# Storing a layer's spectra in eight transfers of 32 rows, and loading the first stage's transform constant and weight tile first

**Profiler page.** How to read it: one execution, slowest core, us unless ns; L and a number is a source line. 1 busy time by engine, 2 the same in 40 slices (tenths; PEclk the granted TensorE clock), 3 DMA queues, 4 the chain that set the end, 5 groups by cost and what they waited for, 6 DMA issues and landing times. The chain is left out here.

```text
span 965.0 us, 27107 instructions
## 1 busy us (share of the span) xinstructions
PE 783.1 (81%) x10775; PEld 654.0 (68%) x10775; DVE 599.2 (62%) x1112; ACT 517.2 (54%) x868; POOL 122.3 (13%) x120
## 2 busy tenths in 40 slices
PE   5999997872599565787599999985888488979998
PEld 5999996762488443666444444434777488979997
DVE  2454454775847599588777777676666677742222
ACT  0132236863453272565379999004887657765564
POOL 0000000100010054255202222000000100001110
PEclk9999998996899889799799999997999789999999
DMA  6399868542000100000000000004000448831222
GB/s 279 150 373 336 316 203 227 141 98 73 3 1 0 32 9 0 2 0 0 0 2 1 1 1 1 1 1 105 1 0 0 87 89 177 178 81 44 100 106 99
DMA packets 44553, 80.08 MB, mean 83 GB/s; under 512 B 19130, under 2 KB 37568, under 8 KB 40656
## 3 DMA queue, kind: packets, MB, share of 16 engines
q1 hardware_dynamic: 27856, 62.48, 22.7%
q10 hardware_dynamic: 16640, 16.78, 5.1%
HBM read 50.74 MB, written 27.92 MB: 82 GB/s over the span
## 5 line engine op out<-in xcount | busy, mean ns | idle before, releaser
L1473 DVE SCALAR_TENSOR_TENSOR X<-bank,c_power,X 32x512 f32 x128 | 96.8, 757 | 36.4 <-PE bank L1423 32.8
L925 DVE TENSOR_TENSOR X<-X,bank 128x512 f32 x64 | 43.6, 682 | 92.3 <-PE bank L911 92.3
L1616 PE MATMUL bank<-m_xp,m_kf 128*32 128x64 f32 x2048 | 81.6, 246 | 21.9 <-DVE m_xp L1551 10.4
L1616 PEld LDWEIGHTS bank<-m_xp,m_kf 128*32 128x32 f32 x2048 | 80.6, 171 | 23.2 <-issue 23.1
L429 ACT COPY ks_spec<-bank 128x512 f32<-128x512 f32 x64 | 34.3, 589 | 104.1 <-PE bank L357 101.3
L411 DVE COPY ks_rows<-bank 128x512 f32<-128x512 f32 x64 | 41.2, 686 | 72.5 <-PE bank L342 72.5
L215 DVE BATCH_NORM_STATS2 bn<-X 128x6 f32 x128 | 83.1, 683 | 2.9 <-POOL X L1213 1.6
L342 PE MATMUL bank<-ks_fw,ks_src 64*128 64x64 f32 x1024 | 68.7, 298 | 11.4 <-DMA ks_src<-in_L_conv_weights 11.4
L1379 ACT ACTIVATE c_r<-X,c_nrm 32x1024 f32 (+1 forms) x56 | 75.2, 1343 | 2.4 <-DVE c_nrm L1447 1.1
L342 PEld LDWEIGHTS bank<-ks_fw,ks_src 64*128 64x128 f32 x1024 | 68.1, 215 | 11.4 <-issue 11.4
L357 PE MATMUL bank<-ks_fh,ks_rows 64*128 64x128 f32 (+1 forms) x1152 | 72.6, 281 | 0.2 <-ACT ks_spec L429 0.2
(11 more groups left out here) (189 smaller groups left out, 1854.1 us busy)
## 6 DMA issues: line engine op xcount, KB each, us to landing
ks_src<-in_L_conv_weights SPq DMA_DIRECT2D x8, 2048.0 KB, 8.2
kf<-ks_spec ACTq DMA_DIRECT2D x16, 1024.0 KB, 8.7
m_kf<-kf SPq DMA_DIRECT2D x32, 512.0 KB, 8.0
X<-in_x SPq DMA_DIRECT2D x4, 2048.0 KB, 13.7
out_y<-X SPq DMA_DIRECT2D x16, 512.0 KB, 2.6
l_wb<-in_L_conv_weights_r SPq DMA_DIRECT2D x4, 512.0 KB, 11.0
l_wb<-in_L_conv_weights_i SPq DMA_DIRECT2D x4, 512.0 KB, 13.7
xf<-f_xm SPq DMA_DIRECT2D x4, 448.0 KB
```

The costliest lines, as they stand in the source:

```text
L925: dve.tensor_tensor(x, x, ps[4 + c % 4][:], ALU.add).then_inc(added, 1)
L1473: dve.scalar_tensor_tensor(x, of.rearrange("p (y x) -> p y x", x=HN), filt.power[at, 2:3], x, ALU.mult, ALU.add).then_inc(added, 1)
L1616: last = pe.matmul(ps[4 * half + m // 8][at:at + C, m % 8 * N:(m % 8 + 1) * N], kf[p][:, j, :, H * half + m], xp[half][:, j, m].rearrange( ...
```

**Old kernel.**

| what | value |
|---|---|
| median of 3 runs | 964.11 us |
| the profiled execution's own time | 966.74 us |
| its span in the profile | 965.0 us |
| TensorE matmuls busy | 783.1 us (81%) |
| VectorE busy | 599.2 us (62%) |
| ScalarE busy | 517.2 us (54%) |
| TensorE's wait for the first weight tile, from the span's start | 11.4 us |
| TensorE's wait for the loads that follow the last store | 17.4 us |

**Computes.**

```python
x = x + _L0_conv_ref(_gn(x), L0_conv_weights_r, L0_conv_weights_i)
x = x + _L1_conv_ref(_gn(x), L1_conv_gain)
x = x + _L2_conv_ref(_gn(x), L2_conv_weight)
x = x + _L3_conv_ref(_gn(x), L3_conv_weights)
```

```python
def _L0_conv_ref(x, weights_r, weights_i):      # K2 = 8, MODES_T = 16, BAND_START = 50
    w = (weights_r + 1j * weights_i).astype(jnp.complex64)
    x_ft = jnp.fft.rfft2(x)
    mix = lambda xs, ws: jnp.einsum('bixy,ioxy->boxy', xs, ws)
    out_ft = out_ft.at[:, :, :K2, :MODES_T].set(mix(x_ft[:, :, :K2, :MODES_T], w[0]))
    ...
    return jnp.fft.irfft2(out_ft, s=(Nx, Nt))

def _L3_conv_ref(x, weights):                   # weights (32, 32, 64, 64)
    x_f = jnp.fft.rfft2(x)
    k_f = jnp.fft.rfft2(weights)
    return jnp.fft.irfft2(jnp.einsum('bchw,ochw->bohw', x_f, k_f), s=(H, W))
```

**Patch.** The store of a group's spectra becomes eight transfers of 32 rows in place of two of 128, with the semaphore counts to match. In the first stage the order of the loads is changed, the transform constant has a semaphore of its own, and each weight tile is loaded in two halves that TensorE waits for one by one.

```diff
@@ kernel_spectra_stage
-    const, loaded = pr.sem("ks_const"), [pr.sem(f"ks_load{p}") for p in range(2)]
+    const, first, loaded = pr.sem("ks_const"), pr.sem("ks_first"), [[pr.sem(f"ks_load{p}{g}") for g in range(2)] for p in range(2)]
...
-                for t, n in ((pr.ident, "ident"), (pr.pair, "pair"), (fw, "ks_fw"), (fh, "ks_fh"), (fh0, "ks_fh0")):
+                sp.dma_start(fw[:], pr.ins["ks_fw"]).then_inc(first, 16)
+
+                def load(n, p):
+                    for g in range(2):
+                        at = slice(g * PIX // 2, (g + 1) * PIX // 2)
+                        sp.dma_start(src[p][:].rearrange("p c m x -> p (c m x)")[:, at],
+                                     pr.ins["L3_conv_weights"][n][:, at]).then_inc(loaded[p][g], 16)
+
+                load(0, 0)
+                for t, n in ((fh, "ks_fh"), (fh0, "ks_fh0"), (pr.ident, "ident"), (pr.pair, "pair")):
                     sp.dma_start(t[:], pr.ins[n]).then_inc(const, 16)
-
-                def load(n, p):
-                    sp.dma_start(src[p][:].rearrange("p c m x -> p (c m x)"), pr.ins["L3_conv_weights"][n]
-                                 ).then_inc(loaded[p], 16)
-
-                for p in range(2):
-                    load(p, p)
+                load(1, 1)
@@ TensorE
-                    if m == 0:
-                        pe.wait_ge(loaded[p], 16 * nth + 16)
                     for g in range(2):
+                        if m == 0:
+                            pe.wait_ge(loaded[p][g], 16 * nth + 16)
...
-                pe.wait_ge(const, 16 * 5)
+                pe.wait_ge(first, 16)
                 for m in range(2):
                     transform_rows(0, 0, m, 0)
+                pe.wait_ge(const, 16 * 4)
@@ l0_forward_stage
                     for part in range(2):
-                        sp.dma_start(pr.xf[q, part].rearrange("c (s k) n -> s c (k n)", s=4),
-                                     xm[q % 2][:, part].rearrange("p s k r b -> p (s k r b)")
-                                     ).then_inc(moved[q % 2], 16)
-                    sp.wait_ge(moved[q % 2], 32 * (q // 2) + 32)
+                        for k in range(4):
+                            sp.dma_start(pr.xf[q, part, :, S * k:S * k + S].rearrange("c k n -> c (k n)"),
+                                         xm[q % 2][k * C:(k + 1) * C, part].rearrange("p s k r b -> p (s k r b)")
+                                         ).then_inc(moved[q % 2], 16)
+                    sp.wait_ge(moved[q % 2], 128 * (q // 2) + 128)
...
-                        act.wait_ge(moved[q % 2], 32 * (q // 2))
+                        act.wait_ge(moved[q % 2], 128 * (q // 2))
```

**Predicted.** The prediction took TensorE idling for a DMA at the first weight tile and at the last spectra store as the limit. It summed 4 + 7 = 11 us, forecasting 953 us, range 949 to 958.

**Effect.** New time over old: 0.9835, so faster.

The kernel after the change takes 949.91 us, the median of 4 runs (948.1 to 953.08), against 964.12 us before. The ratio is 0.9835, with a 95% interval of 0.9808 to 0.9862. By the ratio the change saves 15.9 us (964.12 x 0.0165), and its interval is 13.3 to 18.5 us; the two medians differ by 14.2 us. The forecast was 11 us and 953 us, in a range that began at 949 us. By the ratio the time is 948.2 us, just under the range, and its interval (945.6 to 950.8 us) takes in 949 us. So what the measurement rules out is the forecast saving of 11 us.

What follows compares the result with a forecast made beforehand.

Steps and rivals of the forecast that it cites:

- the earlier groups' stores are off the path: First layer's forward stage: stores of the groups before the last were taken to add nothing to the time.
- The last store's own term: End of first layer's forward stage: last store to reads takes 7 us in place of 14.3, moving the mixing 7 us.
- a cap that costs little: End of the forward block: vector and scalar engines' last copies, ending near 223 us, limit the store's gain only a little.
- Four of sixteen DMA engines: Last store before the change: DMA share 0.23, about 4 of 16 engines; 32-row transfers should spread over all.
- The start: 4 us forecast: First stage: constant and half tile issued first, so TensorE starts near 7.2 us, not 11.40; 4 us shift to stage's end.
- The fear: First matmuls: if their slow phase ends at a fixed time, only 2 us of the 4 remain, time about 955 us.

Runs made afterwards that it cites:

- the other six kernels: The six follow-up kernels: start alone, stores alone, earlier groups' stores only, eight 128-row transfers, load order alone, last group's store only; ratios 0.9933, 0.9914, 0.9935, 0.9999, last two unrated.

**Why the prediction was right in direction and too small.**

The forecast was 11 us less: 4 us from the start of the first stage and 7 us from the last store of the first layer's spectra. The change saved 15.9 us by the ratio.

**The main cause of the gain is the store of the first layer's spectra.** With eight transfers of 32 rows the last store took 5.2 us from issue to the reads in place of 14.3 us, and it no longer waited behind earlier ones. With the stores changed alone, the mixing's first matmul came at 225.2 us in place of 235.1 us, and the time fell by a ratio of 0.9914 (8.3 us). The new start of the first stage gives the rest: changed alone, it moved TensorE's first matmul from 11.4 to 6.5 us, with a ratio of 0.9933.

**The step that failed: "the earlier groups' stores are off the path."** No engine waited for them in the list of waits, but the queue of SyncE that issues the transfers did. It works in order: store, wait until landed, eight reads, next store. Before, that was 14.2 + 5.4 = 19.6 us a group, while the spectra were ready some 15 to 16 us apart (GpSimd's negations, the last step of a group, began at 172.10, 186.99 and 203.07 us). So the queue fell behind, and group 2's spectra, ready at 204.7 us, were stored from 212.6 us. With only groups 0 and 1 stored fast and group 2 as slowly as before, its store began at 204.3 us and the mixing started at 226.2 us, 8.8 us sooner, with a ratio of 0.9935. This step forecast no gain there.

**What that step was worth in the forecast.** Counted from the end of group 2's negations, the mixing came after 30.4 us before the change, 22.1 us with group 2's store alone changed, 22.0 us with the earlier stores alone changed, and 20.3 us after the change. So the last store alone is worth 8.3 us, and the earlier stores add 1.8 us to it: 10.1 us in place of the 7 us that were forecast. Of the 3.1 us that the forecast lacks here, 1.8 us are this step's and 1.3 us the last store's own.

**The last store's own term was too small.** The prediction took 7 us for the new store (4.6 us for eight issues, 2.5 us to land, the shortest that the reads took before). The eight issues took 3.56 us, a transfer landed 2.0 us after its issue (median), and the whole took 5.2 us, so 9.1 us are saved.

**The limit behind it.** The store is 9.1 us shorter and is issued 7.9 us sooner after its spectra are ready, 17.0 us in all, but the mixing gains only 10.1 us of them. ScalarE's copies of the fourth group begin when that group's last negation is done, take 5.8 us, and hold the block open. From the last negation's end to the mixing it was 16.4 us before (218.67 to 235.07) and is 6.25 us after (213.97 to 220.22). The prediction named these copies as a cap that costs little. For the 7 us that it forecast that was so: before the change they ended at 224.45 us, and the mixing would have begun near 228 us. With both gains in the store they end last.

**Four of sixteen DMA engines: right.** The 128-row store had a DMA share of 0.23, which is 3.7 of the 16 engines. The 32-row one has 0.74 in the last store, 11.8 of them. The trace's packet records show it by count. From 220 to 225 us before, 3.8 packets were under way at a time in the mean, most often 4 and never more than 5. In the last store after, from 200.8 to 204 us, it was 14.3, most often 16. A packet of 3,584 bytes took longer than before, 221 ns (median) against 140 ns, so the gain comes from the number under way. That transfers of 32 rows keep all the engines busy stands in the trace of before too. The mixing's weights are loaded there in eight transfers of 32 rows, and the share was 1.02 (160 to 170 us), with 16 packets or more under way throughout (162 to 170 us).

That the number of transfers alone doesn't do it is shown by eight transfers of 128 rows and a quarter of the columns each: share 0.27, 13.1 us, ratio 0.9999. Rows of 3,584 bytes were fast in one form and slow in the other. In the slow forms the destination's outermost dimension has 4 entries, in the fast one 32. The packets under way went with it, 3.8 before and 4.4 with the column slices (220 to 225 us in both), against 14.3. The number of rows doesn't explain it. The last layer stores its output in transfers of 128 rows whose destination is 128 long at the outermost, and there too 16 packets were under way most often (888.3 to 889.8 us before). So in these runs four engines go with four outermost entries, and all of them with 32 and 128; other lengths weren't tried.

**The start: 4 us forecast, 4.93 us measured.** The first half landed in time for a matmul at 6.47 us, where 7.2 us was estimated. With the order changed and whole tiles the first matmul was at 9.53 us, so in these executions the order gives 1.9 us and the halves 3.1 us. The fear was that the slow phase in which TensorE begins ends at a fixed time, so that part of the 4 us is lost. It didn't come true: the trace's first record of the granted clock, where the matmul rate rises, stands at 37.2 us before and at 29.1 us after. Up to that record the phase lasted 25.8 us from the first matmul before and 22.6 us after. The stage's length goes with it. From the first matmul to the first copy of the normalisation after the stage it was 140.1 us before (11.40 to 151.48) and 138.8 us after (6.47 to 145.25). In the other six kernels, with a slow phase of 23.0 to 25.1 us, it was 138.5 to 139.4 us. The profiled executions show the stage's end 6.2 us sooner; the 1.3 us beyond the start's 4.93 us fit the shorter phase (3.2 us less of it, at 108 ns a matmul in place of 58 ns, is about 1.5 us by estimate). In the four other kernels with the first stage as before, which began at 11.3 to 12.6 us, the phase was also shorter than 25.8 us, 23.5 to 24.9 us, so a sooner start isn't needed for that; what sets its length stays open.

**The sum.** 4.9 + 10.1 = 15.0 us, against 15.9 us by the ratio (13.3 to 18.5). Of the 17.4 us between the two spans, 14.85 us are there when the mixing begins. Most of the rest comes in the last layer, where the program is the same: from its normalisation to its inverse stage it was 210.4 us before and 208.0 us after. The granted clock differs there, in windows of before and of after:

```profile
812.00:837.00 25.00, 21.64 (x552) 21.43 (x550) 17.67 (x40) 17.03 (x24) 0.00 (x0) 0.93 0.90 187
837.00:862.00 25.00, 21.94 (x557) 21.72 (x555) 17.71 (x40) 17.78 (x26) 0.00 (x0) 0.93 0.56 115
```

```profile
797.70:822.70 25.00, 21.79 (x585) 21.57 (x583) 18.88 (x43) 18.31 (x27) 0.00 (x0) 1.00 0.91 189
822.70:847.70 25.00, 21.75 (x580) 21.53 (x579) 16.60 (x39) 18.00 (x26) 0.00 (x0) 1.00 0.54 110
```

The same stretch took 209.0 to 214.2 us in the six other kernels, whose last layer is identical. It went largely with the mean granted clock over it: 208.0 and 209.0 us at 0.94 and 0.95, 210.4 to 211.0 us at 0.93, 211.8 and 211.9 us at 0.92, 214.2 us at 0.91. So this part is put down to the execution and not to the change.

**What to carry to other kernels.**

When a transfer runs at a quarter of the DMA engines' share, look at the outermost dimension of its destination before adding transfers; here 32 rows a transfer gave 5.2 us in place of 14.3, while eight transfers with 4 outermost gave nothing. When a queue stores, waits and loads in turn, add up one round of it and compare it with the pace of what feeds it: if the round is longer (19.6 us against 15 to 16), every earlier transfer is on the path of the last one, even though no engine is seen to wait (here 8.4 us with the earlier stores alone changed, and 1.8 us on top of the faster last store). And before adding gains on one path, find what ends next (here copies of 5.8 us), because it takes the surplus of all of them.

**What the runs showed of the hardware that was not expected.**

- TensorE ran its first 22.6 to 25.8 us of continuous work, in all eight kernels, at little more than half its later rate: 192 matmuls of the row transform in 20.74 to 20.75 us (108 ns each) against 64 in 3.69 us (58 ns each). The windows give a granted clock of 1.00 there, but the trace's first record of the clock in the kernel before is at 37.2 us, so the 1.00 ahead of it stands for no record. In windows of one kernel before and after the rate changes:

```profile
34.00:35.00 1.00, 1.00 (x12) 1.00 (x12) 1.00 (x3) 0.00 (x0) 0.00 (x0) 1.00 0.00 0
...
38.00:39.00 1.00, 1.00 (x22) 1.00 (x20) 0.00 (x0) 0.56 (x2) 0.00 (x0) 1.00 0.00 0
```

  These are of the kernel before. The rate rises about where the first record stands, from 12 matmuls in a window to 22; the granted clock in the windows is 1.00 on both sides and would have missed it. What the clock was in the slow phase isn't shown. The kernel after has the higher rate from about 29 us: 12 matmuls in the window from 28 to 29 us, 19 in the next.
- The granted clock dipped to 0.50 at other places from execution to execution. A group of the forward stage took 14.9 to 15.0 us without a dip, 16.1 to 16.3 us with one and 16.9 to 17.1 us with two. Groups 1 and 2 had one dip between them before the change (187.4 to 190.8 us) and three after it (165.6 to 169.0, 182.7 to 186.1 and 192.9 to 196.3 us). The forward stage up to the end of group 2's negations was 1.5 us longer after the change; whether the stores have a part in where the dips fall wasn't settled.
